# Two graph layers on eight cores: an even spread of the turned edges' loads, x in four loads, and four mask steps moved from ScalarE to VectorE

## The chip, the cores and the metric

The kernel runs on the 8 NeuronCores of one Trainium2 chip. Each core takes one batch element of x (2048 nodes of 256 channels, f32) and the whole adjacency; no data goes between cores. The metric is the device time in microseconds of the slowest core.

## The reference

Two layers, each with a residual and a layer norm. Layer 0 is attention over edges, layer 1 a graph attention with four heads of 64:

```python
# layer 0
h1, h2, h3 = x @ W1, x @ W2, x @ W3
e = leaky_relu(h1 @ h2.T, 0.2)                 # 2048 x 2048
p = softmax(where(adj > 0, e, -1e12), axis=-1)
x = layernorm(x + relu(p @ h3))
# layer 1
q = (x @ W).reshape(N, 4, 64)                  # heads
e = q @ a_src (of the neighbour j) + q @ a_dst (of the node i)
e = where(e >= 0, e, 0.2 * e), masked by adj, softmax over j
x = layernorm(x + elu(attn @ q))
```

Besides x (as it is and transposed), each core gets `adj` and `adj_turned`, its transpose, both int32.

## The kernel before

**The dense stage** (`build_dense`) makes layer 0 and q of layer 1 in 16 tiles t of 128 rows. Scores are made with W1 and W2 folded into one matrix, in split f16 (a high and a low part): `make_y` makes a block of 2 tiles on every even tile, `make_e` the scores of tile t+1 in four banks. The code calls "tile t" the pass of the loop in which tile t's probabilities are turned and multiplied and tile t+1's scores are made. In it:

- TensorE: `make_e(t+1)`, `turn_p` (transposes of the high part of p), `make_pv_high` and `make_pv_low` (p times h3), and for the tile before `turn_x1` and `make_q`.
- ScalarE: `relu(t-1)`, `high_pT` (evictions of turned p, four a tile), `leaky`, `exponentials`, `high_x1T`, `copy_q`, and `linked(n)`.
- VectorE: `mask` (score plus edge bias, with the row maximum), `residual`, `moments`, `normalise(t-1)`, `low_x1T`, `make_bias`, the split of p (`split_high`, `split_low`), `turned_edges(j)`.
- GpSimd: the reciprocal standard deviation and a sum of q.
- SP issues nearly all DMAs, from one queue in program order, each behind the waits that its code names.

**Turned edges.** Layer 1's masks need the transposed adjacency as bits. For each row block j of `adj_turned` two halves n = 2j and 2j+1 (512 KB int32 each) are loaded into one of two buffers (`load_turned_edges`, L258), widened by ScalarE (`linked(n)`, L563) and cut to bits by VectorE (`turned_edges(j)`, L738). A half can be loaded once `linked(n-2)` has freed the buffer. Before the change, `links(t)` says which halves tile t links: at its begin (behind `high_pT(t, 0)`) and at its end; tiles 5 to 8 (`THREE_LINKS`) also link one in the middle, behind `leaky(t+1, 0)`. So all 32 halves are linked by the end of tile 13, and tiles 14 and 15 have none. SP issues the load of half n+2 at the place of link n.

**x and W.** x (2 MB) is loaded by one DMA (L294) behind the first two `turn_low` (DMA transposes of the low part of p). The first reader is `residual(0)` in tile 1. `extended_w` (ScalarE, L622 and L624) scales W by a norm and makes its high part, in tile 1 between `high_pT(1, 1)` and `leaky(2, 0)`; VectorE's `low_extended_w` follows in tile 1, between `add_eps(0)` and `mask(2, 2)`.

**The heads** (`build_heads`). For each head h and each block j of neighbours there is a mask of 2048 columns, n = 16h + j. A *step* makes fp8 values from s (a row per node) plus a bias d by a huge scale and Relu on ScalarE (L1234); a *cut* (VectorE, L1330 and L1332) ands them with the edges into two masks. TensorE multiplies them by v (L1153). Head 0's masks come in halves: *near* steps and cuts (columns 0 to 1023), spread over the dense stage's last tiles (`NEAR_STEPS`, `NEAR_CUTS`), and *far* ones, 16 steps on ScalarE and 16 cuts on VectorE behind the dense stage; then come whole ones. Both engines run lists in fixed order. VectorE takes sums at n = 13, 22, 31, ...: `scale_low` and `combine` there, `invert` one mask later, `mix` two later; ScalarE's `grow(k)`, which reads what `mix(k)` wrote, stands behind the whole step first + 4, so the first one behind step 17:

```python
for n in range(NT, H * NT):
    whole_step(n)
    for k, first in enumerate(TAKEN_AT):   # (13, 22, 31, 41, 48, 56)
        if n == first + 4:
            grow(k)                        # act.wait_ge(mixed_full, k + 1)
```

`spread_s(0)` and `spread_s(1)` are SP's: they store the rows of s made so far and load them back to all partitions (`s_near`; `probs`).

Of the kernel before, what the change touches and what calls it, by code (L numbers as in the profile page):

```python
# [19 lines left out]
P = 128  # L20
# [27 lines left out]

NEAR_STEPS = {10: (0, 1), 11: (2, 3), 12: (4, 5), 13: (6, 7), 14: (8,), 15: (9, 10, 11, 12), 16: (13, 14)}
NEAR_CUTS = {11: (0,), 12: (1, 2), 13: (3, 4), 14: (5,)}  # L50

THREE_LINKS = (5, 6, 7, 8)
D_READY = {10: (0, 9), 12: (9, 11), 14: (11, 13), 16: (13, 15)}
# [6 lines left out]
def build_dense(nc, sems, st, s_first, edge_rows, xT, x, adj, adj_turned, w1T, w2T, W3, W, a):  # L60

    N, C = x.shape
    NT = N // P
# [13 lines left out]
    with ExitStack() as ctx:  # L77
# [6 lines left out]
        def sem(name):  # L84
            return sems.enter_context(nc.semaphore(name))
# [59 lines left out]
        xT_loaded = [sem(f"xT_loaded{b}") for b in range(NB)]  # L145
        x_loaded = sem("x_loaded")
        adj_full = [sem(f"adj_full{half}") for half in range(2)]
# [71 lines left out]

        def links(t):  # L220

            n = 2 * t + sum(u < t for u in THREE_LINKS)
            if t in THREE_LINKS:
                return n, n + 1, n + 2
            return (n, None, n + 1) if n < 2 * NT else (None, None, None)

        def turned_with(t):

            ended = [n for n in links(t - 1) if n is not None]
            return [n // 2 for n in ended if n % 2 == 1]  # L230

        def makes_y(t):
# [3 lines left out]
        def sync_program(sp):  # L236
# [43 lines left out]

            def load_linked_after(n):

                if n is not None and n + 2 < 2 * NT:
                    load_turned_edges(n + 2)

            load_turned_edges(0)
            load_turned_edges(1)
            for half in range(2):
                load_edges(1, half)
            for half in range(2):  # L290
                load_edges(2, half)
            for half in range(2):
                turn_low(0, half)
            sp.dma_start(x_all[:], x.rearrange("(t p) c -> p t c", p=P)).then_inc(x_loaded, 16)  # L294
            for t in range(NT - 1):
                begin, middle, end = links(t)
                load_linked_after(begin)
                if t + 3 < NT:
                    load_edges(t + 3, 0)
                load_linked_after(middle)  # L300
                if t + 3 < NT:
                    load_edges(t + 3, 1)
                if t == S_PART_AT[0]:
                    spread_s(0)
                turn_low(t + 1, 0)
                load_linked_after(end)
                turn_low(t + 1, 1)
            spread_s(1)
            sp.wait_ge(edge_turned_full, 1)
# [237 lines left out]
        def scalar_program(act):  # L547
# [107 lines left out]
            for t in range(NT - 1):  # L655
                if t > 0:
                    relu(t - 1)
                high_pT(t, 0)
                begin, middle, end = links(t)
                if begin is not None:  # L660
                    linked(begin)
                high_pT(t, 1)
                if t == 1:
                    extended_w()
                leaky(t + 1, 0)
                if middle is not None:
                    linked(middle)
                if t in S_PART_AT:
# [30 lines left out]
            near_steps(NT - 1, 1)  # L699
            relu(NT - 1)  # L700
            near_steps(NT - 1, 2)
            near_steps(NT - 1, 3)
            high_x1T(NT - 1)
            near_steps(NT, 0)
            copy_q(NT - 1)
            near_steps(NT, 1)

        def vector_program(dve):
# [81 lines left out]
            def residual(t):  # L790
                s = t % 2
                dve.wait_ge(gat_full, t + 1)
                if t == 0:
                    dve.wait_ge(x_loaded, 16)
                nc.vector.tensor_tensor(gat[:], gat[:], x_all[:, t, :], ALU.add).then_inc(summed_full, 1)
# [94 lines left out]
            for t in range(NT - 1):  # L890
# [5 lines left out]
                if t > 0:  # L896
                    for j in turned_with(t):
                        turned_edges(j)
                    residual(t - 1)
                    moments(t - 1)  # L900
# [13 lines left out]
                mask(t + 1, 3)  # L914
                row_maximum(t + 1)
                if t > 0:
                    low_x1T(t - 1)
# [14 lines left out]
                split_low(t + 1, 1)  # L932
                if t == 0:
                    scale_w()
            L = NT - 1
# [6 lines left out]
            st.near_cut(dve, 6)  # L942
            normalise(L - 1)
            st.near_cut(dve, 7)
            low_x1T(L - 1)
# [11 lines left out]
            st.near_cut(dve, 11)  # L957
            st.near_cut(dve, 12)

# [11 lines left out]
def build_heads(nc, sems, st, s_rows, out):  # L971
# [16 lines left out]
    with ExitStack() as ctx:  # L988
        def sb(name, shape, dt):
            return ctx.enter_context(nc.sbuf_tensor(name, shape, dt))  # L990
# [3 lines left out]

        values = sb("values", [P, NT, 2, E], F32)
        v = sb("v", [P, 2, 2, NT, 2, E], F16)
        mean_v = sb("mean_v", [P, H, 2, E], F16)
# [52 lines left out]
        near_mask_full = sem("near_mask_full")  # L1050
        far_step_full = sem("far_step_full")
        far_mask_full = sem("far_mask_full")
        step_full = sem("step_full")
# [19 lines left out]

        LAST = H - 1

        GROUPS = (slice(0, 2), slice(2, 4), slice(4, 6), slice(6, 7), slice(7, 8))
# [39 lines left out]
        def sync_program(sp):  # L1116
# [3 lines left out]
            for h in range(1, H):  # L1120
                if h == 1:
                    sp.wait_ge(st.pT_turned, 4 * NT)
                    for landed in st.pT_lo_full:
                        sp.wait_ge(landed, 16 * NT)
                elif h == 2:
                    sp.wait_ge(far_step_full, NT)
                else:
                    sp.wait_ge(step_full, NT * (h - 2))
# [117 lines left out]
        def scalar_program(act):  # L1246
# [35 lines left out]
            nc.scalar.activation(s_turned_sb[:], acc[0:H * NT, 3, 0:P], ACT.Copy).then_inc(s_turned_full, 1)  # L1282
            near_step(act, NT - 1)
            first_high_part(1)
            first_high_part(2)
            for j in range(5):
                far_step(j)
            act.wait_ge(s_more_full, 1)
            nc.scalar.activation(row_factor[:], s_more[:], ACT.Exp, scale=ALPHA - 1).then_inc(row_factor_full, 1)
            for j in range(5, NT):  # L1290
                far_step(j)
            for n in range(NT, H * NT):
# [54 lines left out]
        def vector_program(dve):  # L1347
            def whole_cut(n):
                h, j = divmod(n, NT)
                dve.wait_ge(step_full, n - NT + 1)  # L1350
                cut(h, j, slice(0, N), mask_full)

            def far_cut(j):
                dve.wait_ge(far_step_full, j + 1)
                cut(0, j, far, far_mask_full)
# [104 lines left out]
            for k in range(NT - SPREAD):  # L1460
# [192 lines left out]
```

## Time and profile before

| What | Value |
|---|---|
| time, median of 3 runs | 416.37 us (416.08 to 417.02) |
| the profiled execution's own time | 416.83 us |
| its span on the slowest core (core 6) | 415.0 us |
| spans of the cores | 408.6 to 415.0 us |
| busy: TensorE, VectorE, ScalarE, GpSimd | 375.3, 331.0, 303.7, 36.4 us |
| DMA | 56.16 MB, mean 135 GB/s |
| dense stage of core 6 | up to about 264 us; heads from 268.9 us |

The profile is of one execution. It names engines PE (TensorE), PEld (its weight loads), DVE (VectorE), ACT (ScalarE), POOL (GpSimd) and SP. A row of the timeline gives start, duration, line, operation, what is written and read, and in brackets how long the engine had been idle and what ended it. Successive instructions of an engine overlap a little, so their distances are some 0.08 us shorter than their durations.

### The profile page before, as it was taken

What the parts mean: (1) busy time and instruction counts of PE and PEld (TensorE: products, weight loads), DVE (VectorE), ACT (ScalarE), POOL (GpSimd) and SP (SyncE); (2) the same over time, 40 slices, a digit from 0 to 9 for tenths busy, and PEclk for the clock granted to TensorE, in tenths of its full rate; (3) what the DMA queues carried; (4) which work ended last, traced back from release to release, by engine and by line L of the source; (5) the groups of instructions that cost most, each with busy time, mean ns of one, the idle gap of its engine ahead of it and who ended that gap; (6) DMA issues with size and microseconds to landing.
All of it is one profiled execution on the core that took longest, in us unless ns stands there. A gap on an engine that the chain in (4) does not pass through costs nothing.

```text
span 414.9 us, 14225 instructions; the slowest of 8 cores (408.6 to 415.0 us)
## 1 busy us (share of the span) xinstructions
PE 375.3 (90%) x6189; PEld 308.6 (74%) x6189; DVE 331.0 (80%) x785; ACT 303.7 (73%) x381; POOL 36.4 (9%) x52
## 2 busy tenths in 40 slices
PE   8898949999998897899999998899997998999990
PEld 8755636777666565568766777798997998999990
DVE  2499658686883892996998976899997999988985
ACT  2537566688568557678887886699999999999143
POOL 0300000010110010110011111100000000000021
PEclk9999989999999999999999999899999999999997
DMA  7945999599676978979786214033100402000014
GB/s 196 259 162 160 241 278 211 150 218 215 192 165 186 263 157 201 219 204 245 203 203 184 46 28 109 3 107 87 73 5 22 137 5 55 6 3 5 5 66 141
DMA packets 51192, 56.16 MB, mean 135 GB/s; under 512 B 35437, under 2 KB 40762, under 8 KB 50746
## 3 DMA queue, kind: packets, MB, share of 16 engines
q1 hardware_dynamic: 50698, 53.66, 49.3%
q0 software_dynamic: 432, 1.60, 2.0%
q8 instruction: 48, 0.79, 0.7%
q14 instruction: 14, 0.11, 0.1%
HBM read 43.12 MB, written 2.14 MB: 109 GB/s over the span
## 4 chain that ended last, share of the span: by engine, by line
DVE 27%; ACT 25%; PE 20%; DMA 13%; issue 10%; SPq 2%; POOL 1%; POOLq 0%; DVEq 0%; ACTq 0%
ACT masks L1234 16%; DMA adjT_in<-adj_turned 9%; PE e_ps L399 7%; DVE masks L1330 4%; DVE masks L1332 4%; DVE probs L775 3%; DMA probs<-xT 3%; PE out_ps L446 2%; PE out_ps L447 2%; ACT probs L587 2%; PE out_ps L454 2%; DVE probs L753 2%; DVE values L1361 2%; ACT probs L575 2%; DVE probs L782 2%
## 5 line engine op out<-in xcount | busy, mean ns | idle before, releaser
L1153 PE MATMUL acc<-v,masks 128*128 128x65 f16 x4096 | 129.5, 193 | 5.7 <-DVE masks L1332 4.0
L1153 PEld LDWEIGHTS acc<-v,masks 128*128 128x128 fp8e4 x4096 | 128.5, 97 | 6.7 <-DVE masks L1332 5.0
L1234 ACT ACTIVATE masks<-probs,d_huge 128x2048 fp8e4<-128x2048 f32 (+1 forms) x64 | 108.3, 1774 | 0.0
L446 PE MATMUL out_ps<-h_hi,pT_hi 128*128 128x257 f16 x256 | 60.8, 277 | 6.6 <-ACT pT_hi L595 5.0
L447 PE MATMUL out_ps<-h_lo,pT_hi 128*128 128x256 f16 x256 | 60.4, 275 | 0.0
L399 PE MATMUL e_ps<-xT_hi,y_hi 128*128 128x512 f16 x128 | 48.6, 380 | 3.0 <-DVE bankmax L753 2.1
L1330 DVE SCALAR_TENSOR_TENSOR masks<-masks,adjT 128x512 int32<-128x512 int32 (+1 forms) x80 | 46.2, 577 | 6.0 <-ACT masks L1234 6.0
L399 PE MATMUL e_ps<-xT_hi,y_lo 128*128 128x512 f16 x128 | 48.5, 379 | 0.0
L399 PE MATMUL e_ps<-xT_lo,y_hi 128*128 128x512 f16 x128 | 48.5, 379 | 0.0
L1332 DVE TENSOR_TENSOR masks<-masks,adjT 128x512 int32<-128x512 int32 (+1 forms) x80 | 46.3, 579 | 0.0
L753 DVE CUSTOM_DVE_ANT_0 probs<-e_ps,edge_bias 128x512 f32<-128x512 f32 x64 | 43.4, 682 | 0.8 <-PE e_ps L399 0.7
L595 ACT ACTIVATE pT_hi<-pT_ps 128x512 f16<-128x512 f16 x64 | 37.8, 591 | 7.8 <-PE pT_ps L432 7.8
L563 ACT ACTIVATE adjT<-adjT_in 128x1024 fp8e4<-128x1024 int32 x32 | 34.1, 1065 | 12.0 <-DMA adjT_in<-adj_turned 12.0
L782 DVE TENSOR_TENSOR probs<-probs 128x1024 f16<-128x1024 f32 x32 | 39.2, 1225 | 1.1
L446 PEld LDWEIGHTS out_ps<-h_hi,pT_hi 128*128 128x128 f16 x256 | 25.3, 99 | 14.4 <-ACT pT_hi L595 7.4
L603 ACT ACTIVATE gat<-out_ps,rden 128x256 f32<-128x256 f32 x16 | 7.6, 475 | 38.8 <-DVE rden L788 38.8
L575 ACT ACTIVATE probs<-probs 128x1024 f32<-128x1024 f32 x32 | 33.6, 1053 | 2.6 <-DVE bankmax L753 2.6
L587 ACT ACTIVATE probs<-probs,shift 128x1024 f32<-128x1024 f32 x32 | 35.0, 1150 | 0.0
L775 DVE CAST probs<-probs 128x1024 f16<-128x1024 f32 x32 | 28.1, 878 | 5.3 <-ACT probs L587 5.2
L454 PE MATMUL out_ps<-h_hi,pT_lo 128*128 128x257 f16 x256 | 31.4, 274 | 0.0
L447 PEld LDWEIGHTS out_ps<-h_lo,pT_hi 128*128 128x128 f16 x256 | 25.3, 99 | 4.1
L454 PEld LDWEIGHTS out_ps<-h_hi,pT_lo 128*128 128x128 f16 x256 | 25.1, 98 | 3.6
(147 smaller groups left out, 538.1 us busy)
## 6 DMA issues: line engine op xcount, KB each, us to landing
adj_in<-adj SPq DMA_DIRECT2D x32, 512.0 KB, 5.3
adjT_in<-adj_turned SPq DMA_DIRECT2D x32, 512.0 KB, 5.7
probs<-s_rows SPq DMA_DIRECT2D x3, 1024.0 KB, 5.2
probs<-xT SPq DMA_DIRECT2D x4, 512.0 KB, 11.4
x_all<-x SPq DMA_DIRECT2D x1, 2048.0 KB, 13.5
out<-x_all SPq DMA_DIRECT2D x16, 128.0 KB, 1.8
v<-values POOLq DMA_DIRECT2D x3, 520.0 KB, 5.7
q<-w SPq DMA_DIRECT2D x2, 256.0 KB, 8.2
```

The costliest lines, as they stand in the source:

```text
L399: ins = nc.tensor.matmul(e_ps[:, n % E_RING, :], y[:, slot, k, row:row + P], xt[:, bank, k, :], start=(i == 0), stop=(i == 3 * KC - 1))
L446: nc.tensor.matmul(out_ps[:, 0:C + 1], w_hi, h3_hi[:, j, :], start=(j == 0), stop=False)
L447: ins = nc.tensor.matmul(out_ps[:, 0:C], w_hi, h3_lo[:, j, :], start=False, stop=False)
L454: ins = nc.tensor.matmul(out_ps[:, 0:C + 1], pT_lo[:, (2 * t + half) % LOW_RING, m, :], h3_hi[:, j, :], start=False, stop=(j == NT - 1))
L575: nc.scalar.activation(p_f32[:, cols], p_f32[:, cols], ACT.Prelu, alpha=ALPHA).then_inc(leaky_full, 1)
L587: nc.scalar.activation(p_f32[:, cols], p_f32[:, cols], ACT.Exp, bias=shift[:, t % 2:t % 2 + 1]).then_inc(probs_full, 1)
L753: nc.vector.tensor_tensor_reduce(out=p_f32[:, cols], in0=e_ps[:, n % E_RING, :], in1=edge_bias[:, cols], scale=1.0, scalar=-3e38, op0=ALU. ...
L782: nc.vector.tensor_tensor(p_lo[:, cols], p_f32[:, cols], p_hi[:, cols], ALU.subtract).then_inc(p_lo_full, 1)
L1153: ins = nc.tensor.matmul(into, weights, v[:, h % 2, l, j, m], start=(first and unit == m == l == 0), stop=True, skip_group_check=True)
L1234: nc.scalar.activation(masks[:, slot(NT * h + j), 0, cols], s_row, ACT.Relu, bias=d_huge[:, h, j:j + 1], scale=HUGE, saturate=False).then_ ...
L1330: nc.vector.scalar_tensor_tensor(out=mask_words[:, slot(NT * h + j), 1, words], in0=at, scalar=EDGE_BITS, in1=edges, op0=ALU.bitwise_xor, ...
L1332: nc.vector.tensor_tensor(at, at, edges, ALU.bitwise_and).then_inc(full, 1)
```

## The change

Four edits.

1. `THREE_LINKS` is gone: every tile links half 2t at its begin and 2t+1 at its end, except the last ones: half 29 is linked in tile 15 behind `high_pT(15, 1)`, half 30 behind `relu(15)`, half 31 behind `high_x1T(15)`. VectorE's `turned_edges` and SP's loads follow.
2. x is loaded in four quarters of 512 KB: one behind tile 1's edges, and one at the end of tiles 0, 1 and 2.
3. `extended_w` moves to the end of tile 0, and VectorE's `scale_w` to behind `row_maximum(1)`.
4. Far steps 3, 7, 11 and 15 of head 0 are made by VectorE (`own_step`), a comparison with -d instead of the scaled Relu, each right ahead of its cut. The near steps and cuts move by a place: near step 14 and near cut 13 are now made inside the heads stage, and near steps 12 and 13 as the dense stage's last.

```diff
-NEAR_STEPS = {..., 14: (8,), 15: (9, 10, 11, 12), 16: (13, 14)}
+NEAR_STEPS = {..., 14: (8,), 15: (9, 10, 11), 16: (12, 13)}
-THREE_LINKS = (5, 6, 7, 8)
...
+            def load_x(quarter):
+                tiles = slice(quarter * NT // 4, (quarter + 1) * NT // 4)
+                sp.dma_start(x_all[:, tiles], x[tiles.start * P:tiles.stop * P].rearrange("(t p) c -> p t c", p=P)
+                             ).then_inc(x_loaded[quarter], 16)
             load_turned_edges(0)
             load_turned_edges(1)
             for half in range(2):
                 load_edges(1, half)
+            load_x(0)
             for half in range(2):
                 load_edges(2, half)
             for half in range(2):
                 turn_low(0, half)
-            sp.dma_start(x_all[:], x.rearrange("(t p) c -> p t c", p=P)).then_inc(x_loaded, 16)
             for t in range(NT - 1):
-                begin, middle, end = links(t)
-                load_linked_after(begin)
+                load_turned_edges(2 * t + 2)
                 if t + 3 < NT:
-                    load_edges(t + 3, 0)
-                load_linked_after(middle)
-                if t + 3 < NT:
-                    load_edges(t + 3, 1)
+                    for half in range(2):
+                        load_edges(t + 3, half)
                 if t == S_PART_AT[0]:
                     spread_s(0)
                 turn_low(t + 1, 0)
-                load_linked_after(end)
+                if t < NT - 2:
+                    load_turned_edges(2 * t + 3)
                 turn_low(t + 1, 1)
+                if t < 3:
+                    load_x(t + 1)
+            load_turned_edges(2 * NT - 1)
             spread_s(1)
...
             # ScalarE, tile t
                 high_pT(t, 0)
-                if begin is not None:
-                    linked(begin)
+                linked(2 * t)
                 high_pT(t, 1)
-                if t == 1:
-                    extended_w()
                 leaky(t + 1, 0)
-                if middle is not None:
-                    linked(middle)
...
                 if t > 0:
                     copy_q(t - 1)
-                if end is not None:
-                    linked(end)
+                if t == 0:
+                    extended_w()
+                if t < NT - 2:
+                    linked(2 * t + 1)
...
             # ScalarE, tile 15
             high_pT(NT - 1, 1)
+            linked(2 * NT - 3)
             high_pT(NT - 1, 2)
...
             relu(NT - 1)
+            linked(2 * NT - 2)
             near_steps(NT - 1, 2)
-            near_steps(NT - 1, 3)
             high_x1T(NT - 1)
+            linked(2 * NT - 1)
+            copy_q(NT - 1)
             near_steps(NT, 0)
-            copy_q(NT - 1)
             near_steps(NT, 1)
...
+        OWN_STEPS = (3, 7, 11, 15)
...
             # ScalarE, heads
-            near_step(act, NT - 1)
+            near_step(act, NT - 2)
             first_high_part(1)
             first_high_part(2)
+            near_step(act, NT - 1)
             for j in range(5):
-                far_step(j)
+                if j not in OWN_STEPS:
+                    far_step(j)
...
             # VectorE, heads
+            def own_step(j):
+
+                dve.wait_ge(s_head_full, 1)
+                dve.wait_ge(st.s_part_loaded[1], 16)
+                dve.wait_ge(minus_d_full, 1)
+                nc.vector.tensor_scalar(masks[:, slot(j), 0, far], s_all[:, 0, far], minus_d[:, j:j + 1], 2.0,
+                                        ALU.is_ge, ALU.mult, saturate=False).then_inc(own_step_full, 1)
+
             def far_cut(j):
-                dve.wait_ge(far_step_full, j + 1)
+                if j in OWN_STEPS:
+                    own_step(j)
+                    dve.wait_ge(own_step_full, 1 + OWN_STEPS.index(j))
+                else:
+                    dve.wait_ge(far_step_full, j + 1 - sum(own < j for own in OWN_STEPS))
                 cut(0, j, far, far_mask_full)
...
-            near_cut(dve, 13)
+            near_cut(dve, 12)
...
-            for j in range(14, NT):
+            for j in range(13, NT):
                 near_cut(dve, j)
+            nc.vector.tensor_scalar(minus_d[:], sd[:, H, :], -1.0, None, ALU.mult).then_inc(minus_d_full, 1)
```

## Rows read from the trace of the kernel before

**Rows 1.** The cores' spans and mean clocks, of core 6.

```profile
core 6: 415.0 us, clock 0.985
```

**Rows 2.** Busy times by stretch, core 6, dense stage, cut at the tiles' ends.

```profile
core 6: us, PE busy (x) PEld busy (x) DVE busy (x) ACT busy (x) POOL busy (x), PEclk, DMA share, GB/s
45.90:65.20 19.30, 14.20 (x98) 9.84 (x96) 13.33 (x33) 10.56 (x17) 0.55 (x1) 0.91 0.90 263
65.20:78.80 13.60, 13.60 (x109) 10.05 (x108) 9.22 (x24) 9.77 (x16) 1.28 (x2) 1.00 0.86 192
78.80:91.40 12.60, 12.60 (x98) 8.92 (x96) 11.43 (x26) 9.14 (x15) 1.46 (x2) 1.00 0.81 151
105.00:168.30 63.30, 55.82 (x410) 38.53 (x408) 43.32 (x100) 41.49 (x66) 5.91 (x8) 0.97 0.82 189
168.30:208.40 40.10, 39.15 (x302) 27.95 (x301) 33.69 (x78) 30.83 (x50) 3.95 (x6) 1.00 0.84 218
234.90:247.80 12.90, 12.81 (x100) 9.00 (x99) 10.54 (x26) 9.94 (x17) 2.13 (x3) 1.00 0.19 43
247.80:266.00 18.20, 14.40 (x165) 12.56 (x162) 13.59 (x42) 11.20 (x19) 3.68 (x5) 1.00 0.24 62
```

**Rows 3.** Who waited for whom, core 6: us in total, times, longest.

```profile
ACT adjT L563 <- DMA adjT_in<-adj_turned: 12.5, 7, 2.6
```

**Rows 4.** Timeline of core 6, tile 1, on ScalarE, VectorE and TensorE.

```profile
49.49 0.47 ACT L603 ACTIVATE gat<-out_ps,rden 128x256 f32<-128x256 f32 x1 [3.86 <-DVE rden L788]
...
52.98 1.06 ACT L563 ACTIVATE adjT<-adjT_in 128x1024 fp8e4<-128x1024 int32 x1 [2.52 <-DMA adjT_in<-adj_turned]
...
55.83 0.71 DVE L851 TENSOR_TENSOR w_ext_lo<-q,w_ext_hi 128x528 fp32r<-128x528 f32 x1 [3.64 <-ACT w_ext_hi L624]
...
57.80 0.69 PE L465 MATMUL x_ps<-ident,x_all 128*128 128x128 f32 x2 [5.10 <-DVE x_all L816]
...
58.50 0.42 PE L447 MATMUL out_ps<-h_lo,pT_hi 128*128 128x256 f16 x1
...
61.14 0.27 PE L446 MATMUL out_ps<-h_hi,pT_hi 128*128 128x257 f16 x1
```

**Rows 5.** The turned halves' buffer, core 6: time to landing of its 32 loads.

```profile
DMA to landing us min/median/max: 3.7/5.6/14.3
```

**Rows 6.** Busy times by stretch, core 6, heads.

```profile
272.00:292.00 20.00, 19.36 (x641) 19.27 (x638) 19.44 (x49) 20.00 (x19) 0.86 (x1) 1.00 0.40 127
292.00:320.00 28.00, 24.47 (x790) 23.96 (x787) 24.63 (x41) 28.00 (x18) 0.00 (x0) 1.00 0.03 9
```

**Rows 7.** Busy times by stretch, core 3, tiles 5 to 8 and 9 to 11.

```profile
103.30:158.90 55.60, 53.63 (x409) 37.74 (x408) 42.57 (x99) 41.20 (x66) 5.86 (x8) 1.00 0.83 208
158.90:202.00 43.10, 39.86 (x303) 27.79 (x301) 34.39 (x80) 31.06 (x51) 4.02 (x7) 1.00 0.83 212
```

**Rows 8.** Timeline of core 3, ScalarE, tile 10.

```profile
181.41 1.15 ACT L1234 ACTIVATE masks<-s_near,d_huge 128x1024 fp8e4<-128x1024 f32 x1 [2.87 <-DMA s_near<-s_first]
```

**Rows 9.** Timeline of core 6, heads, ScalarE and VectorE.

```profile
271.73 5.29 ACT L1234 ACTIVATE masks<-probs,d_huge 128x1024 fp8e4<-128x1024 f32 x5
...
290.27 0.74 DVE L1409 SCALAR_TENSOR_TENSOR mixed<-sums,unscale,hrden 128x512 f32<-128x512 f32 x1
...
292.30 0.61 ACT L1264 ACTIVATE grown<-mixed 128x512 f32<-128x512 f32 x1
```

**Rows 10.** VectorE's groups by form, core 6: count, busy us and mean ns.

```profile
L782 DVE TENSOR_TENSOR probs<-probs 128x1024 f16<-128x1024 f32 x32 | 39.2, 1225 | 1.1
L732 DVE TENSOR_SCALAR edge_bias<-adj_in 128x1024 bf16<-128x1024 int32 x32 | 23.0, 723 | 0.0
L1330 DVE SCALAR_TENSOR_TENSOR masks<-masks,adjT 128x256 int32<-128x256 int32 x32 | 13.3, 417 | 0.5 <-ACT masks L1234 0.5
L816 DVE TENSOR_SCALAR x_all<-gat,meanvar,rstd 128x256 f32<-128x256 f32 x16 | 6.6, 412 | 0.2
L1409 DVE SCALAR_TENSOR_TENSOR mixed<-sums,unscale,hrden 128x512 f32<-128x512 f32 x7 | 5.2, 746 | 0.0
L1425 DVE SCALAR_TENSOR_TENSOR x_all<-mixed,x_all 128x512 f32<-128x512 f32 x7 | 4.8, 686 | 0.0
```

More of the change, by code:

```diff
@@ L47 @@
 S_PART_AT = (9, 14)
-NEAR_STEPS = {10: (0, 1), 11: (2, 3), 12: (4, 5), 13: (6, 7), 14: (8,), 15: (9, 10, 11, 12), 16: (13, 14)}
+NEAR_STEPS = {10: (0, 1), 11: (2, 3), 12: (4, 5), 13: (6, 7), 14: (8,), 15: (9, 10, 11), 16: (12, 13)}
 NEAR_CUTS = {11: (0,), 12: (1, 2), 13: (3, 4), 14: (5,)}
-THREE_LINKS = (5, 6, 7, 8)
 D_READY = {10: (0, 9), 12: (9, 11), 14: (11, 13), 16: (13, 15)}
@@ L145, in build_dense @@
         xT_loaded = [sem(f"xT_loaded{b}") for b in range(NB)]
-        x_loaded = sem("x_loaded")
+        x_loaded = [sem(f"x_loaded{quarter}") for quarter in range(4)]
         adj_full = [sem(f"adj_full{half}") for half in range(2)]
@@ L218, in build_dense @@
         ones_made = sem("ones_made")
[L220 to L230, printed above, removed]
         def makes_y(t):
@@ L279, in spread_s @@
                              ).then_inc(s_part_loaded[part], 16)
-            def load_linked_after(n):
-                if n is not None and n + 2 < 2 * NT:
-                    load_turned_edges(n + 2)
+            def load_x(quarter):
+                tiles = slice(quarter * NT // 4, (quarter + 1) * NT // 4)
+                sp.dma_start(x_all[:, tiles], x[tiles.start * P:tiles.stop * P].rearrange("(t p) c -> p t c", p=P)
+                             ).then_inc(x_loaded[quarter], 16)
             load_turned_edges(0)
@@ L658, in scalar_program @@
                 high_pT(t, 0)
-                begin, middle, end = links(t)
-                if begin is not None:
-                    linked(begin)
+                linked(2 * t)
                 high_pT(t, 1)
-                if t == 1:
-                    extended_w()
                 leaky(t + 1, 0)
-                if middle is not None:
-                    linked(middle)
                 if t in S_PART_AT:
@@ L792, in residual @@
                 dve.wait_ge(gat_full, t + 1)
-                if t == 0:
-                    dve.wait_ge(x_loaded, 16)
+                if t % (NT // 4) == 0:
+                    dve.wait_ge(x_loaded[t // (NT // 4)], 16)
                 nc.vector.tensor_tensor(gat[:], gat[:], x_all[:, t, :], ALU.add).then_inc(summed_full, 1)
@@ L896, in vector_program @@
                 if t > 0:
-                    for j in turned_with(t):
-                        turned_edges(j)
+                    turned_edges(t - 1)
                     residual(t - 1)
@@ L915, in vector_program @@
                 row_maximum(t + 1)
+                if t == 0:
+                    scale_w()
                 if t > 0:
@@ L932, in vector_program @@
                 split_low(t + 1, 1)
-                if t == 0:
-                    scale_w()
             L = NT - 1
@@ L943, in vector_program @@
             normalise(L - 1)
+            turned_edges(L - 1)
             st.near_cut(dve, 7)
@@ L957, in vector_program @@
             st.near_cut(dve, 11)
-            st.near_cut(dve, 12)
+            turned_edges(L)
         stage = Store()
@@ L995, in build_heads @@
         values = sb("values", [P, NT, 2, E], F32)
+        minus_d = sb("minus_d", [P, NT], F32)
         v = sb("v", [P, 2, 2, NT, 2, E], F16)
@@ L1051, in build_heads @@
         far_step_full = sem("far_step_full")
+        minus_d_full = sem("minus_d_full")
+        own_step_full = sem("own_step_full")
         far_mask_full = sem("far_mask_full")
@@ L1125, in sync_program @@
                 elif h == 2:
-                    sp.wait_ge(far_step_full, NT)
+                    sp.wait_ge(far_step_full, NT - len(OWN_STEPS))
+                    sp.wait_ge(own_step_full, len(OWN_STEPS))
                 else:
@@ L1290, in scalar_program @@
             for j in range(5, NT):
-                far_step(j)
+                if j not in OWN_STEPS:
+                    far_step(j)
             for n in range(NT, H * NT):
```

## The prediction, made before the changed kernel was run

> **What bounds the kernel now.** I first read the span of the slowest core, core 6, 415.0 us [rows 1]: the time is its. Then I cut that span at the ends of TensorE's last low product of each tile and asked for the busy times of each stretch [rows 2]. Tile 2 takes 13.6 us and tile 3 12.6, with TensorE busy for all of it: even tiles make a block of y, odd ones don't. These are the lengths of a tile bound by TensorE. Three places are longer. Tile 1 takes 19.3 us with 14.2 busy. Tiles 5 to 8 take 63.3 us together, where two even and two odd tiles at their own length would take 52.4. Tiles 9 to 11 take 40.1 where 38.8 would do.
>
> The waits of core 6 name a cause: ScalarE stood still for turned edges (`linked`) 7 times, 12.5 us in all [rows 3]. The list of its instructions puts one of these waits in tile 1 and the other six in tiles 5 to 8, the tiles with three links; tiles 2 to 4 and 9 to 13, with two, have none. A link sits between ScalarE's evictions, so its wait holds the chain eviction, leaky, exponential, split, turning.
>
> Tile 1 I read instruction by instruction [rows 4]. The load of x (2 MB) stands in SP's queue right ahead of turned half 2, and that half has the longest landing of all, 14.3 us [rows 5]. ScalarE waits 2.52 us for it, then makes the extended W. VectorE's next instruction but for that is the low part of W; it waits 3.64 us, until 55.83, and `mask` and `normalise` stand behind it. TensorE waits 5.10 us for `normalise`. It then runs at the lower clock (1.2 GHz): a matmul of `make_pv_high` takes 0.42 us at 58.5 and 0.27 from 61.1 on.
>
> Behind the dense stage come the four heads, from 268.9 us. From 272 to 320 ScalarE is busy all the time (20.00 of 20.00, 28.00 of 28.00), VectorE 19.44 of 20.00 and then 24.63 of 28.00, TensorE 19.36 and 24.47 [rows 6]. So ScalarE's steps set when head 1's masks are there, and TensorE waits for them; VectorE has next to nothing to spare while head 0's far half is cut.
>
> **The change, part by part.** *x in four loads, W earlier.* The first quarter goes out behind tile 1's edges; turned half 2 no longer has 2 MB in front. `extended_w` moves to tile 0's end: two instructions of 528 columns on ScalarE, each shorter than a link's 1.06 us for 1024, in front of an idle time of 3.86 us [rows 4]. So they cost nothing there; without that cover they'd be at most 2.1. `scale_w` is two of the smallest instructions on VectorE, a place earlier. So VectorE starts the low part of W when the variance is done, 3.64 us earlier, and TensorE's transpose moves as much. TensorE then waits 5.10 - 3.64 = 1.5 us. Behind 247.8 it waits 3.8 us in several pieces with the clock at 1.00 [rows 2], so I count the slow stretch as gone: 57.80 to 61.1 is 3.3 us at half speed, 1.6 saved. Together **-5.2**. If the clock falls all the same, -3.6. The other quarters add 0.5 MB to tiles 0, 1 and 2; the DMA engines are busy 0.90, 0.86 and 0.81 of tiles 1 to 3 [rows 2]. They go ahead of the next turned half, which has nearly a tile (12.6 us) of slack against a usual landing of 5.6 [rows 5]; they cost nothing unless landings reach 12 us. The later quarters are first read at tiles 4, 8 and 12.
>
> *Two halves a tile.* Tiles 5 to 8 lose the middle link. Every load then has about a tile between issue and use, as in tiles 2 to 4. If the starving ends, the four tiles go from 63.3 to 52.9, the 52.4 and 0.5 for what odd tiles with waits of other kinds still lose: **-10.4**. Only core 6 has that much to win: core 3's four tiles take 55.6 [rows 7]. So I must ask what the slowest core will be. In tiles 9 to 11 core 3 needs 43.1 and core 6 40.1. Core 3's ScalarE waits there for `s_near`, 2.87 us at one place [rows 8]; that load stays, so I add half the difference, **+1.5**. Core 3 ended tile 0 1.0 earlier than core 6, so starts differ: **+1.0** for whichever is last.
>
> *The four halves that move to the end.* Tile 14 gets one link, tile 15 three. ScalarE is busy 9.94 of 12.9 us in tile 14 and 11.20 of 18.2 behind it [rows 2], so 4.2 us more find room; links 30 and 31 take the places of near steps 11 and 13, and the near steps follow one place later. VectorE's `turned_edges(15)` replaces a near cut of twice as many instructions. I take **+0.3**, with 2 as the bound if all three links of tile 15 fell on busy places. SP waits for link 29 before it issues half 31, and `spread_s(1)` queues behind, under 1 us late, with its row needed some 15 us later. Half 31 lands in 5.6 us, at most 14.3 [rows 5], and its link comes some 10 us after its issue, so it is hidden unless it lands like the one behind x: then 4.
>
> *The far steps.* ScalarE gives away 4 of 16, 1.05 us each (5.29 for 5 [rows 9]), and gets near step 14 into the stretch ahead of its far steps. It reaches `grow(0)`, behind whole step 17, at 271.73 + 1.05 + 12 x 1.05 + 0.15 + 2 x 1.90 = 289.3 (0.15 for the row factor, 1.90 a whole step), where it came at 292.30. But `grow(0)` waits for `mix(0)`, which VectorE makes behind far cut 15, so behind all four of its own steps. VectorE takes up near cut 13 (two of 0.42 that overlap a little, 0.67), the negated d (0.10) and four steps. No row shows such a step, 1024 f32 to fp8 with a scalar read per partition. `make_bias`, 1024 elements with one source, takes 0.72 us on the mean; a two-source op of 1024 takes 1.225 [rows 10]. A scalar by pointer costs 0.06: `mix` 746 ns beside 686 for `add_positive`, the same 512 elements. So 0.78 us if it runs as `make_bias` does, 1.29 at most, and not below 0.72, since `make_bias` converts as much and reads no pointer. I take 0.78, by the nearest operation, and count all of it, since the cut behind waits for its end.
>
> On the type, the Trainium skill ("DVE: opcode table, instruction layouts, handler registers and perf-mode slots", section 7) says that a one-source operation with an fp8 or fp32 stream still reaches the mode of two elements per cycle. By that rule the sum stays as it is; were it not so, it would be 2.0 us longer. No row here shows an fp8 output from VectorE.
>
> `mix(0)` ended at 290.27 + 0.74 = 291.0. It now ends 0.77 + 4 x 0.78 = 3.9 later, less the 0.5 us that VectorE idled in the stretch [rows 6]: 294.4. ScalarE, 3 us early, stands still for 5.1 us and goes on 2.1 us *later* than before. From there ScalarE sets head 1's masks as now, and everything behind moves with it: **+2.1**. VectorE, 3.4 us behind, need only get down to those 2.1 behind, out of the 3.4 us that it idles from 292 to 320 [rows 6].
>
> **Sum.** -5.2 - 10.4 + 1.5 + 1.0 + 0.3 + 2.1 = -10.7. The profiled execution took 416.83 (span 415.0), which gives 406.1; the median of the runs is 0.46 below it, so 405.6.
>
> **Rivals.**
> A. *The far steps run one element a cycle.* 1.29 instead of 0.78, four times: `mix(0)` ends 2.0 later still, 407.6. For it: `normalise`, 412 ns for 256 elements [rows 10], could be read as that rate, though its two pointers explain it too.
> B. *The starving only moves.* Every core fetches the same bytes, its engines busy 0.82 to 0.84 of the tiles 5 to 11 [rows 2, 7], and now all cores are fast at the same time. If the slowest core's tiles 5 to 8 still take 59.9, 7 of the 10 us are lost: 412.6. For it: tiles 9 to 11 are long on core 3 with two links a tile. Against it: what waits there is `s_near`, not turned edges.
> C. *ScalarE isn't held at `grow(0)`*, because VectorE gets through its stretch faster than I add up. VectorE then bounds head 1, with 3.9 us more work against the 3.9 that it idled from 272 to 320: the heads stay as long as they are, 403.5. Against it: VectorE was busy 19.44 of 20.00 us there.
> D. *Slower: DMA throughput bounds the dense stage.* The bytes don't change, so each microsecond saved at one tile is waited for at another, and the stage ends when it did; the heads' +2.1 is left: 418.5. It decides as soon as the dense stage gains under 2.1 us. For it: shares up to 0.90. Against it: tiles 2 and 3 lose nothing at 0.86 and 0.81, and the engines stand at 0.19 in tile 14 [rows 2].
>
> **How the numbers follow.** Forecast 0.52, own range 403 to 408.5 (clock +1.6, end of the dense stage up to +2, differences between cores 2 either way). A 0.18, B 0.14, C 0.09, D 0.07. The range takes in C and A and the near part of B: 401.5 to 411.5. Changes within 0.2% can't be told from none here; the runs before differ by 0.23%. Only D is slower: 0.07; 0.01 for a sum that cancels; faster 0.92.
>
> **What would show it.** No wait of TensorE over 2 us in tile 1, the clock full there, tile 1 about 14 us; tiles 5 to 8 about 53 on every core; no wait for turned edges from tile 2 on. Own steps of 0.78 us. ScalarE idle some 5 us before the first `grown`, and more idle for TensorE in head 1, not less. I would be wrong by most if landings of turned halves stay at 8 us and more, or if a fuller queue delays the turned low parts of p.

## The result, and the profile after

The changed kernel takes 405.34 us (median, 404.86 to 406.07), beside 416.23 us (415.09 to 417.02) of the kernel before on the same chip: ratio 0.974, interval 0.9713 to 0.9765. 405.6 was predicted. In some executions of these kernels the cores of a die run at a lower clock and the time is longer; such executions are left out of every median, ratio and mean here. In the profiled execution (406.07 us) core 4 is the slowest, at 404.3 us. On every core I cut the span where tile 0's and tile 15's last low products end. What follows the end of tile 15 takes 159.0 to 159.1 us on seven cores (159.8 on core 0), so the cores differ ahead of it.

Spans, with mean clocks, of four cores of the changed kernel:

```profile
core 2: 398.8 us, clock 0.994
core 3: 400.7 us, clock 0.990
core 4: 404.3 us, clock 0.994
core 6: 402.7 us, clock 0.994
```

Busy times by stretch, changed kernel, core 4, with the columns of [rows 2]: tiles 1, 2 and 3, tiles 5 to 8, tiles 9 to 11, tile 14:

```profile
46.00:61.50 15.50, 12.86 (x98) 9.02 (x98) 13.70 (x31) 11.93 (x20) 0.95 (x1) 1.00 0.88 224
61.50:75.20 13.70, 13.70 (x110) 10.06 (x109) 9.63 (x25) 9.77 (x16) 1.28 (x2) 1.00 0.96 263
75.20:87.70 12.50, 12.50 (x97) 8.87 (x96) 11.34 (x26) 9.14 (x15) 1.47 (x2) 1.00 0.78 196
101.30:153.80 52.50, 52.50 (x410) 37.92 (x408) 43.15 (x99) 37.82 (x62) 5.92 (x8) 1.00 0.77 200
153.80:195.60 41.80, 39.46 (x302) 27.77 (x301) 33.15 (x77) 30.73 (x50) 3.91 (x6) 1.00 0.78 192
222.10:235.10 13.00, 12.92 (x102) 9.06 (x100) 10.64 (x26) 10.83 (x18) 2.24 (x3) 1.00 0.48 123
```

Tiles 5 to 8 stand against the 63.30 of [rows 2] and the 55.60 of [rows 7]: TensorE is busy for all of their 52.50 us. On the eight cores these tiles take 52.4 to 52.5. The clock is 1.00 in tile 1, which takes 15.5 us here, where [rows 2] has 19.30.

The link's group, from the page, and the landing of its loads, core 4:

```profile
L550 ACT ACTIVATE adjT<-adjT_in 128x1024 fp8e4<-128x1024 int32 x32 | 34.1, 1064 | 0.0
...
DMA to landing us min/median/max: 3.6/5.2/13.4
```

ScalarE never waits for a turned half any more; the 12.5 us of [rows 3] are gone. Yet one landing still takes 13.4 us. No link on any core waited for it: with nearly a tile between issue and use, this late landing cost nothing.

In tile 1 there is a wait that I had not foreseen. Timeline of core 4, tile 0's end and tile 1:

```profile
42.25 0.59 POOL L324 TENSOR_TENSOR scale<-square_sum,minus_half 128x1 f32<-128x1 f32 x1 [9.73 <-issue]
42.87 0.15 DVE L830 TENSOR_SCALAR scale<-scale 128x1 f32<-128x1 f32 x1 [2.83 <-POOL scale L324]
...
43.93 2.19 ACT L574 ACTIVATE probs<-probs,shift 128x1024 f32<-128x1024 f32 x2 [1.73 <-DVE shift L752]
...
55.62 0.44 PE L452 MATMUL x_ps<-ident,x_all 128*128 128x128 f32 x2 [1.27 <-DVE x_all L801]
```

and of core 3, the same instructions:

```profile
38.70 0.59 POOL L324 TENSOR_TENSOR scale<-square_sum,minus_half 128x1 f32<-128x1 f32 x1 [8.38 <-issue]
...
40.33 0.14 DVE L830 TENSOR_SCALAR scale<-scale 128x1 f32<-128x1 f32 x1
...
42.12 0.15 DVE L752 TENSOR_SCALAR shift<-topmax 128x1 f32<-128x1 f32 x1 [0.83 <-ACT topmax L567]
```

The wait for `normalise` is 1.27 us (1.5 was predicted; 1.04 on the six cores other than 0 and 4), in place of the 5.10 of [rows 4]. But `scale_w` reads GpSimd's reciprocal of W's norm, and on core 4 VectorE stands still for that for 2.83 us, the shift and the exponentials behind it. On core 0 the wait is 3.08 us; the other six cores have none. They take 13.6 to 13.7 us for tile 1, cores 0 and 4 take 15.7 and 15.5.

The heads. Busy times of core 4, 14 to 34 and 34 to 62 us behind tile 15's last low product, as in [rows 6], and the timeline of ScalarE and VectorE up to the first `grown`:

```profile
259.20:279.20 20.00, 20.00 (x663) 19.94 (x660) 19.79 (x49) 17.33 (x16) 0.86 (x1) 1.00 0.27 80
279.20:307.20 28.00, 23.34 (x732) 22.39 (x729) 26.18 (x45) 25.63 (x15) 0.00 (x0) 1.00 0.12 41
```

```profile
260.02 4.25 ACT L1225 ACTIVATE masks<-probs,d_huge 128x1024 fp8e4<-128x1024 f32 x4
...
265.01 0.75 DVE L1352 TENSOR_SCALAR masks<-probs,minus_d 128x1024 fp8e4<-128x1024 f32 x1
265.79 0.43 DVE L1324 SCALAR_TENSOR_TENSOR masks<-masks,adjT 128x256 int32<-128x256 int32 x1
...
280.79 0.74 DVE L1415 SCALAR_TENSOR_TENSOR mixed<-sums,unscale,hrden 128x512 f32<-128x512 f32 x1
281.57 0.63 ACT L1255 ACTIVATE grown<-mixed 128x512 f32<-128x512 f32 x1 [5.04 <-DVE mixed L1415]
```

An own step takes 0.78 us up to the cut behind it, and ScalarE, which had no wait in [rows 9], waits 5.04 us for `mix(0)`. VectorE, not ScalarE, is full now from 259 to 279. TensorE does 0.64 us more in the first of the two stretches than in [rows 6] and 1.13 less in the second (23.34 against 24.47).

The Trainium skill ("DVE: opcode table, instruction layouts, handler registers and perf-mode slots", section 7) says that a one-source operation with an fp8 stream reaches the mode of two elements per cycle, and the trace agrees: 1024 elements take 0.75 us, about as long as in `make_bias` and less than the 1.225 us of the two-source operation in [rows 10].

### The profile page after: what moved, and what is told of

Its sections match the earlier page's. It is cut to its first block, busy times and chain, and to the rows that moved or that the text cites. A ratio compares the mean times of both kernels' runs of the same rounds, so it can differ in the third digit from the quotient of the medians.

```text
span 404.3 us, 14237 instructions; the slowest of 8 cores (398.8 to 404.3 us)
## 1 busy us (share of the span) xinstructions
PE 371.6 (92%) x6189; PEld 306.5 (76%) x6189; DVE 333.4 (82%) x790; ACT 299.3 (74%) x377; POOL 37.3 (9%) x52
## 4 chain that ended last, share of the span: by engine, by line
PE 34%; DVE 29%; ACT 17%; issue 11%; DMA 6%; POOL 2%; SPq 1%; POOLq 0%; DVEq 0%; ACTq 0%
PE e_ps L386 13%; ACT masks L1225 11%; DVE masks L1326 5%; DVE masks L1324 5%; PE out_ps L433 5%; PE out_ps L441 4%; PE out_ps L434 4%; DMA probs<-xT 3%; DVE values L1367 2%; PE x_ps L462 2%; PE pT_ps L419 2%; PE y_ps L369 2%; DMA s_first<-s_rows_sb 2%; DVE probs L738 1%; DMA s_near<-s_first 1%
## 5 line engine op out<-in xcount | busy, mean ns | idle before, releaser
L1144 PEld LDWEIGHTS acc<-v,masks 128*128 128x128 fp8e4 x4096 | 128.6, 97 | 10.1 <-DVE masks L1326 8.0
L1225 ACT ACTIVATE masks<-probs,d_huge 128x2048 fp8e4<-128x2048 f32 (+1 forms) x60 | 104.1, 1816 | 0.0
L433 PE MATMUL out_ps<-h_hi,pT_hi 128*128 128x257 f16 x256 | 59.8, 274 | 2.7 <-ACT gat L590 1.5
```

The lines of the kernel that those rows point to most:

```text
L433: nc.tensor.matmul(out_ps[:, 0:C + 1], w_hi, h3_hi[:, j, :], start=(j == 0), stop=False)
L1144: ins = nc.tensor.matmul(into, weights, v[:, h % 2, l, j, m], start=(first and unit == m == l == 0), stop=True, skip_group_check=True)
L1225: nc.scalar.activation(masks[:, slot(NT * h + j), 0, cols], s_row, ACT.Relu, bias=d_huge[:, h, j:j + 1], scale=HUGE, saturate=False).then_ ...
```

## The experiments

The slowest of eight cores is a noisy measure, as its start and its waits for DMAs vary from run to run, so I also give the mean over the cores of all runs compared, and "the tail": from the end of tile 15's last low product to the end of the span, in the profiled execution, on most of its cores.

| Kernel | median us | ratio to before (interval) | mean core us | tail us |
|---|---|---|---|---|
| before | 416.23 to 417.30, four sets | 1 | 410.5 to 411.2, three sets | 157.0 |
| after | 405.34 | 0.974 (0.971 to 0.977) | 401.1 | 159.1 |
| e1_x_w | 412.71 | 0.989 (0.985 to 0.993) | 406.6 | 157.1 |
| e2_links | 409.81 | 0.984 (0.980 to 0.988) | 404.9 | 158.0 |
| e3_own_steps | 418.47 | 1.0035 (1.0007 to 1.0064) | 412.4 | 158.4 |
| e4_no_own_steps | 404.23 | 0.970 (0.966 to 0.974) | 399.9 | 158.2 |
| e5_scale_later | 405.90 | 0.975 (0.970 to 0.980) | 401.3 | 159.1 |
| e6_grow_later | 402.63 | 0.968 (0.963 to 0.973) | 398.4 | 156.3 |
| e7_near_later | 403.80 | 0.970 (0.966 to 0.975) | 399.8 | 159.1 |
| e8_three_together | 400.54 | 0.962 (0.957 to 0.968) | 397.1 | 156.2 |
| e9_spread_later | 401.69 | 0.963 (0.958 to 0.968) | 397.7 | 156.3 |
| e10_all_later_no_own_steps | 403.24 | 0.966 (0.961 to 0.971) | 399.3 | 158.2 |
| e11_three_own_steps | 401.86 | 0.962 (0.957 to 0.967) | 397.3 | 155.5 |
| e12_scale_in_place | 401.16 | 0.961 (0.956 to 0.966) | 397.7 | 156.2 |

The kernels e1 to e4, e5 to e8 and e9 to e12 shared a chip and the runs of before (417.19, 417.25 and 417.30 us). None of the three sets has runs of the changed kernel, so compare with it by the ratios. The intervals of e4, e6 and e7 overlap that of the changed kernel (0.971 to 0.977): what each of them changes alone is read from the tail and from the stretches, not from its time.

**Parts alone.** e1 is the kernel before with edits 2 and 3 of the change, e2 with edit 1 and the move of the near steps and cuts of edit 4, e3 with the own steps of edit 4; e4 is the changed kernel without them.

```diff
 # e1: the kernel before, with
+            load_x(0)                  # behind tile 1's edges; the others at the end of tiles 0, 1, 2
-            sp.dma_start(x_all[:], x.rearrange("(t p) c -> p t c", p=P)).then_inc(x_loaded, 16)
+                if t == 0:
+                    extended_w()       # ScalarE, tile 0's end; scale_w behind row_maximum(1)
 # e2: the changed kernel without these lines and without own steps
 # e3: the kernel before, with
+                if j in OWN_STEPS:
+                    own_step(j)
 # e4: the changed kernel, with
-        OWN_STEPS = (3, 7, 11, 15)
+        OWN_STEPS = ()
```

> The kernel before with only x in four loads and the extended W (with scale_w) at tile 0's end; three links a tile in tiles 5 to 8 and all 16 far steps on ScalarE as before. My theory (the turned half behind 2 MB of x held ScalarE, VectorE's low W, normalise and then TensorE, and its clock fell): tile 1 shrinks from 19.3 us to 14.0, or to 15.5 on a core where VectorE's scale_w has to wait for GpSimd's reciprocal, and nothing else moves: 411 to 412.7 us. Rival, the starving only moves: the quarters of x push the turned halves of tiles 2 and 3 late, waits for turned edges appear there, and the gain is under 2.5 us: 414 or more.

> The kernel before with only the even spread of the links (two halves a tile, the last three in tile 15, near steps a place later, near step 14 and near cut 13 inside the heads stage); x in one load, W in tile 1, all far steps on ScalarE. My theory (the third half of a tile is asked too late and starves): tiles 5 to 8 take about 53 us on every core, where the slowest had 63.3; tile 1's wait stays; near step 14 ahead of the far steps costs ScalarE and the heads 1.05 us. 416.2 - 10.4 + 1.5 + 1.0 + 0.3 + 1.05 = 409.7 us. Rival, DMA throughput bounds: tiles 5 to 8 stay at 58 or more on the slowest core and the time is 413 or more.

> The kernel before with only far steps 3, 7, 11 and 15 made by VectorE; near steps, near cuts, links, x and W as before. My theory (ScalarE is held at its first grown by VectorE's mix): mix ends 4 x 0.78 + 0.1 - 0.5 = 2.7 us later, at 293.7 on the clock of before, ScalarE came there at 292.3 and now comes at 288.1, so it idles 5.6 us and everything behind is 1.4 us later: 417.6 us. Rival, ScalarE's load is what bounds head 1's masks and is now 4.2 us lighter: up to 4 us shorter, 412 to 416.

> The changed kernel with all 16 far steps back on ScalarE (near step 14 and near cut 13 stay in the heads stage). My theory: mix ends earlier than ScalarE gets to its first grown, no idle time there; ScalarE is 1.05 us later than in the kernel before by near step 14 alone, so head 1's last mask comes 53.4 us after the heads' first matmul, against 54.4 changed and 52.4 before. 1.1 us under the changed kernel: 404.2, ratio to before 0.971. Rival, the own steps pay: 406 or more.

All four came out near what was expected. The waits of e1, core 0, and of e2, core 3, their slowest:

```profile
ACT adjT L570 <- DMA adjT_in<-adj_turned: 8.4, 5, 2.8
...
DVE scale L852 <- POOL scale L344: 1.8, 1, 1.8
```

```profile
PE x_ps L445 <- DVE x_all L794: 6.8, 4, 5.2
DVE w_ext_lo L829 <- ACT w_ext_hi L604: 3.6, 1, 3.6
ACT adjT L543 <- DMA adjT_in<-adj_turned: 2.6, 1, 2.6
```

Tiles 5 to 8 of e2 on core 3, with the columns of [rows 2]:

```profile
105.30:157.70 52.40, 52.40 (x410) 37.88 (x409) 43.07 (x98) 37.82 (x62) 5.92 (x8) 1.00 0.84 202
```

With x and W alone, tile 1 takes 13.6 us on five cores (14.4 to 15.5 on the others) and the starving of the links stays, 55.7 to 60.2 us for tiles 5 to 8. With the spread alone, tiles 5 to 8 take 52.4 on every core, and the 3.6 us in tile 1, and the one wait for half 2 there, are still to be seen. So the two parts act in different places, and rival B's place, a starving that only moves, isn't there in either.

The own steps alone cost 1.4 us of tail (157.0 to 158.4). In the changed kernel they cost 0.9 (159.1 against 158.2). In time e4 isn't clearly below the changed kernel: ratio 0.970 (0.966 to 0.974) beside 0.974 (0.971 to 0.977). ScalarE's first `grown` in e4, core 4, whose last low product ends at 239.8 us:

```profile
275.19 0.61 ACT L1254 ACTIVATE grown<-mixed 128x512 f32<-128x512 f32 x1
```

It comes 35.4 us behind that end, without a wait, where it came 34.3 behind in the kernel before (292.30 in [rows 9], end at 258.0): 1.1 us later, about near step 14's length. e2 shows the same.

**What holds the changed kernel.** Three edits on it, each alone and then together.

```diff
 # e5: VectorE, tile 0
                 row_maximum(t + 1)
-                if t == 0:
-                    scale_w()
...
                     low_y(makes_y(t))
+                if t == 0:
+                    scale_w()
 # e6: ScalarE, whole steps
-                    if n == first + 4:
+                    if n == first + {0: 7, 1: 6}.get(k, 4):
                         grow(k)
 # e7: ScalarE, tile 10
-                if t in NEAR_STEPS:
+                if t in NEAR_STEPS and t > 10:
                     near_steps(t, 0)
...
                     linked(2 * t + 1)
+                if t == 10:
+                    near_steps(t, 0)
```

> The changed kernel with scale_w behind low_y(1) on VectorE instead of behind row_maximum(1); extended_w stays at tile 0's end. In the changed kernel's trace VectorE waited 2.8 and 3.1 us for GpSimd's reciprocal on cores 4 and 0, the two slowest, and on no other. My theory: that wait delays make_bias and the shift of tile 1 there and is what keeps tile 1 at 15.5 instead of 14; without it those two cores are 1.7 us shorter and the time, set by the slowest, is 1 to 1.7 us lower: 403.7 to 404.4, ratio 0.970. Rival: tile 1 is long for another reason and the time doesn't change.

> The changed kernel with ScalarE's first grown behind whole step 20 instead of 17 and its second behind 28 instead of 26; the four own steps stay. My theory: ScalarE then never stands still for mix, its 3 us lead is kept, and VectorE alone bounds head 1's masks: its waits for ScalarE of 2.3 us there vanish, so head 1's last mask comes 51.8 us after the heads' first matmul instead of 54.4, 2.5 us less: 402.8, ratio 0.968. Rival: VectorE was late by its own work, not ScalarE by its wait, and the last mask moves by less than 0.5 us.

> The changed kernel with near step 0 of tile 10 moved from behind leaky(11, 0) to the end of tile 10, ahead of near step 1. ScalarE waited there for s_near 2.9 us on core 4, and tile 10 took 15.1 us instead of 13.65. My theory: the load has landed at tile 10's end, the wait is gone, two steps fit into the idle time ahead of relu, and the slowest cores are 1 to 1.5 us shorter: 404. Rival: the DMA engines are full, the next transfer is waited for instead, and nothing changes.

> The changed kernel with all three: scale_w behind low_y(1), the first two grown later, near step 0 later. If they are separate places, as my theory has it, the gains add: 405.3 - 1.4 - 2.5 - 1.2 = 400.2 us, ratio 0.962. Rival, they hide each other (the slowest core changes, or the DMA engines take back what is won): 402 or more.

e6, timeline of ScalarE on core 4 and the stretch of 14 to 34 us and of 34 to 62 us behind its low products (which end at 243.3):

```profile
280.17 0.61 ACT L1255 ACTIVATE grown<-mixed 128x512 f32<-128x512 f32 x1
280.69 15.24 ACT L1225 ACTIVATE masks<-probs,d_huge 128x2048 fp8e4<-128x2048 f32 x8
296.24 0.63 ACT L1255 ACTIVATE grown<-mixed 128x512 f32<-128x512 f32 x1 [0.30 <-DVE mixed L1415]
```

```profile
257.30:277.30 20.00, 16.71 (x540) 16.41 (x537) 19.80 (x49) 20.00 (x18) 0.86 (x1) 1.00 0.33 83
277.30:305.30 28.00, 27.14 (x888) 26.93 (x888) 27.90 (x49) 27.70 (x17) 0.00 (x0) 1.00 0.17 53
```

The wait of 5.04 us is gone, and the tail falls by 2.8 us to 156.3, below the 157.0 of the kernel before. ScalarE and VectorE are both full now. e6 moves `grow(1)` too, but there the changed kernel has no wait. So what the own steps cost came from the place of `grow(0)` in ScalarE's fixed order, not from the steps as such.

e7 takes away the wait for `s_near` in tile 10. Its core 4, tiles 9 to 11:

```profile
153.70:192.50 38.80, 38.80 (x303) 27.91 (x302) 33.19 (x77) 32.23 (x51) 4.63 (x6) 1.00 0.90 217
```

38.8 us, with TensorE busy throughout, on seven cores, where the changed kernel took 38.9 to 42.4. Core 5 takes 40.6, as TensorE waits 1.88 us there for the turned low part of p, the wait that the next experiments go after. The mean core is 1.3 us shorter.

e5 missed: no gain in the median, and none in the mean core. Its core 3:

```profile
45.51 0.72 ACT L609 ACTIVATE q<-q,scale 128x512 f32<-128x512 f32 x1 [0.82 <-DVE scale L830]
```

VectorE's wait is gone, but ScalarE now waits 0.82 us for the scale, on every core, and tile 1 takes 13.9 us on all eight, where the changed kernel had 15.5 and 15.7 on two and 13.6 to 13.7 on six. In its profile the slowest cores were late for other reasons: cores 0, 2 and 3 took 42.5 to 42.8 us for tiles 9 to 11, core 4 began 3.0 us late. What a wait on two of eight cores costs shows only where no other wait makes another core the slowest.

e8 came out as expected, 400.54. It is the lowest median of all kernels here.

**On top of the three.** In e8 tile 10 still took 15.7 to 15.8 us on three cores, with another wait. Timeline of core 4 there:

```profile
179.54 1.07 PE L441 MATMUL out_ps<-h_hi,pT_lo 128*128 128x257 f16 x8 [1.85 <-DMA pT_lo<-probs]
```

In SP's queue `spread_s(0)` stands ahead of the transposes of p's low part. (The expectation of e9 puts it at 1.5 MB; it is a store of the s rows, the wait until they have landed, and a load of 512 KB.)

SP's rows of e8, core 4:

```profile
162.36 0.38 SPq L260 DMA_DIRECT2D s_first<-s_rows_sb  x1
167.87 0.35 SPq L264 DMA_DIRECT2D s_near<-s_first  x1
168.32 1.25 SPq L252 DMA_TRANSPOSE pT_lo<-probs  x1
...
170.30 4.27 SPq L252 DMA_TRANSPOSE pT_lo<-probs  x1
```

```diff
 # e9: e8, and on SP
-                if t == S_PART_AT[0]:
-                    spread_s(0)
                 turn_low(t + 1, 0)
...
                 turn_low(t + 1, 1)
+                if t == S_PART_AT[0]:
+                    spread_s(0)
 # e10: e9 with OWN_STEPS = ()      e11: e9 with OWN_STEPS = (3, 7, 11)      e12: e9 without the edit of e5
```

> The version with three edits (scale, grown, near step 0 later) and a fourth: the load of s_near (spread_s(0)) is issued behind both transposes of p's low part, not ahead of them. With three edits tile 10 took 15.7 us on three of eight cores, and TensorE waited there 1.9 to 2.3 us for the transposed low part. Theory: the transposes stand behind the 1.5 MB of s rows in the queue; behind the edit tile 10 takes 13.7 and tiles 9 to 11 38.8 on every core, and the slowest core gains what it lost there, 1.6 us: 399.0, ratio to the kernel before 0.958. Rival: the transposes are late because the DMA engines are full, and wait as long in any order: 400.5, ratio 0.962.

> The same four edits, with all 16 far steps on ScalarE. Theory: the own steps cost time only because grow(0) held ScalarE; with grow later, ScalarE sets the pace of head 1 when it makes all steps. From the dense stage's end the kernel then takes 158.2 us, as with all steps on ScalarE and grown in its old place, against 156.3 with own steps and grown later: 2 us slower than the run with own steps, 401.0, ratio 0.963. Rival: VectorE's 3.1 us of own steps cost as much as ScalarE's 4.2 us are worth: equal within 0.5 us.

> The same four edits, with three own steps (3, 7, 11) and step 15 on ScalarE. Theory: with four, VectorE is busy all of the time from 280 to 290 us and is the bound; with none, ScalarE is. VectorE with one step less is 0.78 us ahead, ScalarE 1.05 us behind: 155.5 us from the dense stage's end, 0.7 better than with four, 398.3, ratio 0.957. Rival: VectorE isn't what bounds, then ScalarE's 1.05 us shows: 0.5 to 1 us slower than with four.

> The same without the edit on scale_w. With it, tile 1 took 13.9 us on all eight cores; without it 13.6 on the cores whose GpSimd makes the reciprocal in time and 15.5 on the others (two of eight in one profile, none in others). Theory: the slowest of eight cores is often one of the others: 0.3 to 1.0 us slower than with the edit, 399.6. Rival: they are few enough that the 0.3 us counts more: 0.3 us faster.

e9 gained nothing (401.69). Tile 10 takes 13.7 us on all cores, as the theory had it; but `s_near` is issued later and lands later, and ScalarE waits for it at tile 10's end. Core 1, where the near step shows this, and its tile 11:

```profile
180.89 2.19 ACT L1227 ACTIVATE masks<-s_near,d_huge 128x1024 fp8e4<-128x1024 f32 x2 [3.14 <-DMA s_near<-s_first]
```

```profile
178.60:192.70 14.10, 12.97 (x98) 8.82 (x96) 11.65 (x28) 11.81 (x18) 1.13 (x2) 1.00 0.93 268
```

Tile 11 takes up to 14.1 us where 12.5 would do: the wait has moved by a tile. A near step a tile later still wasn't tried.

e10 is 1.5 us slower than e9 in the median, 1.6 in the mean core and 1.9 in the tail: with `grow` out of the way the own steps pay, where they cost 0.9 us before. e11's tail is 155.4 to 155.6 us on seven cores, as expected, so VectorE, one step of 0.78 us lighter, was the bound. In the median no gain is seen (401.86 against 401.69). In its profiled execution the slowest core ended tile 0 at 49.8 us, 4 us later than most. e12 was expected above e9 and is 0.5 us below it in the median, and equal in the mean core: that `scale_w` waits on some cores (two of eight in its profile) costs no more, in these runs, than moving it costs on all. The medians of e8, e9, e11 and e12 lie within 1.3 us, and their intervals overlap: all four beat both kernels, and which is best isn't settled.

## Why the prediction was right, and where it was not

The time was right, 405.34 for 405.6. Its terms, for core 4 after against core 6 before:

| Term | predicted | measured | from |
|---|---|---|---|
| tile 1 | -5.2 | -3.8 | 19.3 to 15.5 us |
| tiles 5 to 8 | -10.4 | -10.8 | 63.3 to 52.5 |
| tiles 9 to 11 | +1.5 | +1.7 | 40.1 to 41.8 |
| the slowest core's start | +1.0 | +0.1 | end of tile 0, 45.9 to 46.0 |
| behind the dense stage | +0.3 + 2.1 | +2.1 | tail, 157.0 to 159.1 |
| sum | -10.7 | -10.7 | 415.0 to 404.3 |

*Tile 1 is the step that missed.* The prediction took `scale_w` for "two of the smallest instructions on VectorE, a place earlier" and asked for their length, not for what they wait for. On cores 0 and 4 they wait for GpSimd. Of the 2.83 us on core 4, 0.83 is what VectorE waits there anyway, for ScalarE's `topmax` (core 3 waits for it right behind, ahead of its shift); the remaining 2.0 are about the difference between 13.6 and 15.5. On the other six cores the term is right: transpose wait 1.04, full clock, 13.6 us against the "about 14" of the text. The clock's part, 1.6, held too: the clock is 1.00 in tile 1 on all cores, and TensorE's busy time in the tile fell on core 6 from the 14.20 us of [rows 2] to 12.57. GpSimd's delay may come with the change itself. In the kernels that load x in four parts GpSimd's reciprocal begins later than 40 us into the span on 23 of 88 cores; in the kernel before, e2 and e3, which load it at once, on none of 24 (39.3 at the latest). The trace has two `MODIFY_POOL_CONFIG` of GpSimd right ahead of the gap (at 32.09 and 32.13 us on core 4), and the same pair ahead of the gap before its reduction. That these fetch something that the earlier load of x holds up would fit, but no run tests it.

*The spread* was right in place and size, on every core, and e2 shows it alone. *Tiles 9 to 11* were right in cause, `s_near`, which core 4 waits for 2.9 us and e7 ends, and in part by luck in size. Half of the 3.0 us between two cores was an allowance. Core 4 now takes 15.1 and 14.2 us for tiles 10 and 11, all that core 3 took before. But tile 9, 13.0 to 14.5 us before, takes 12.5 to 12.7 on every core of every kernel with the spread, a gain that the prediction didn't look for. *The slowest core's start* was an allowance that this execution didn't need. It is real all the same: tile 0 ended between 44.3 and 49.8 us in the profiles of these kernels.

*The heads* were right in mechanism: `grow(0)` held for 5.04 us (5.1 predicted), the own step 0.78 us (0.78), TensorE idler in head 1. Behind the dense stage 2.4 were predicted and 2.1 measured. But the split was not seen: e2, which has no own steps, has a tail 1.0 longer than before, and e4 one 1.2 longer. I had counted the three late links at 0.3 and put near step 14's 1.05 us of ScalarE into the term of the far steps, where it vanished in ScalarE's wait. The late links themselves cost nothing where they stand: tiles 14 and 15 take 13.0 and 10.1 us on nearly every core, before as after. The move of the near steps by a place costs about 1 us by itself, and the own steps 0.9 on top.

The sum came out exactly because a missed wait of 1.4 was paid for by 0.9 of an allowance that wasn't used and by 0.5 of small terms. The range, not the agreement to 0.3 us, is what the argument supported. Rival A falls with the step's 0.78 us, B with the 52.5 us on all cores, C with the wait at `grow(0)`, D with the shares of [rows 2] beside those of after: tile 2 now runs at a DMA share of 0.96 and still at its own 13.7 us.

## What to carry to other kernels

When an instruction is moved earlier, ask what it reads and when that is ready on the slowest core: here it was 0.15 us long and waited 2.8. When work goes from one engine to another and both run lists in a fixed order, move the instruction that reads the other engine's result too: here four own steps cost 0.9 us with `grow` in its old place and gained 1.9 with it moved. In a kernel whose time is that of the slowest of eight cores, read each stage on all cores: a wait taken from two of them can be real and still not show.

## What the runs showed of the hardware

- VectorE's compare of 1024 f32 with a scalar per partition to fp8 takes 0.70 to 0.75 us, as long as `make_bias` from int32 to bf16 [rows 10], and 0.74 to 0.79 up to the start of the cut that waits for it.
- GpSimd's reciprocal begins 6.6 to 10.7 us after the reduction before it on that engine has ended, with no releaser shown, late on different cores in each execution: 9.7 and 10.0 us on cores 4 and 0 of the changed kernel, 6.75 to 8.4 on the others. Two `MODIFY_POOL_CONFIG` stand between the two. What makes it late isn't known.
- A DMA transpose of p's low part occupies SP's queue for 1.22 to 1.25 us in the median of every core; in e8, the second behind the load of `s_near` took 4.27 on core 4.
